# The preparing block of a two-layer kernel is merged into its linear attention

## The chip, the cores and the metric

The kernel runs on one core of one Trainium2 chip. The metric is the device time of one execution in microseconds; the median of several is compared. TensorE (PE in the rows; PEld its weight loads), VectorE (DVE), ScalarE (ACT), GpSimd (POOL) and SyncE (SP, whose queue starts nearly all DMA transfers) run their own instruction streams and meet through semaphores. SBUF is the on-chip memory, PSUM the accumulators that TensorE writes.

## The reference, cut to what matters

Two layers on x (32 batches of 56 rows, 256 wide) with a context of 32 batches of 1500 rows. The change touches the first step, a linear attention with 16 heads; the mixture of experts, the softmax attention over the same context and the quantized network behind it stay as they are.

```python
def _layernorm(x, axis=-1, eps=1e-05):
    m = jnp.mean(x, axis=axis, keepdims=True)
    v = jnp.var(x, axis=axis, keepdims=True)
    return (x - m) / jnp.sqrt(v + eps)
...
        q = query @ Wq.T
        gate = jax.nn.sigmoid(query @ Wg.T + bg)
        kvp = kv @ Wkv.T
        k, v = jnp.split(kvp, 2, axis=-1)
        q = _feature_map(q.reshape(B, L, H, hd).transpose(0, 2, 1, 3))
        k = _feature_map(k.reshape(B, S, H, hd).transpose(0, 2, 1, 3))
        v = v.reshape(B, S, H, hd).transpose(0, 2, 1, 3)
        kv_summary = jnp.einsum('bhsd,bhse->bhde', k, v)
        k_sum = k.sum(axis=-2)
        z = 1.0 / (jnp.einsum('bhld,bhd->bhl', q, k_sum)[..., None] + EPS)
        attn = jnp.einsum('bhld,bhde->bhle', q, kv_summary) * z
        attn = attn.transpose(0, 2, 1, 3).reshape(B, L, D)
        out = attn * gate @ Wo.T
...
    x = x + _L0_xattn_ref(_layernorm(x, axis=-1), ctx_2048, L0_xattn_Wq, L0_xattn_Wg, L0_xattn_bg, L0_xattn_Wkv, L0_xattn_Wo)
```

The feature map is x + 1 for positive x and exp(x) otherwise.

## The kernel before

**Order of the program.** `build` calls `prepare`, `linear_attention`, `route`, `experts` and `attention_and_network`, each one or more blocks. At the end of a block all engines meet (line 57 or 199 in the trace), so none begins the next before the last has finished.

**`prepare` (lines 55 to 181).** SyncE fetches the five 256 x 256 weights (queries, gates, keys, values, output; L91), x (L96), the gates' bias (L98), the context of batches 0 and 1 (L36, L37) and the three weights of the last network (L105 to L107), in this order on one queue. GpSimd makes the identity, the head mask and constants. TensorE turns each weight (L151, four transposes each), ScalarE copies four of them out of PSUM (L160), VectorE splits the keys' weight into a high and a low half (L172, L174). VectorE takes mean and variance of x's 16 tiles (L189, L192), ScalarE the root (L162), VectorE the reciprocal (L181).

**`linear_attention` (lines 197 to 608).** Batches go in 16 pairs p; a batch's context is 12 rows on each of 125 partitions. A pair has 12 steps j of two such rows, six steps for each batch. In each step the order written by hand is, on TensorE: transpose the rows of step j + 3 (`transpose_context`, L303), multiply those of step j + 2 by the keys' weight in three products of halves (`keys`, 12 matmuls), add the outer product of key features and rows of step j (`key_sums`, 12 matmuls). ScalarE makes the high halves (`context_high` L430, `feature_high` L451, `row_high` L443) and the exponential (`key_exp` L435); VectorE the low halves (`context_low` L516, `feature_low` L531) and the features (`feature` L523, L525); GpSimd the rows' low half (`row_low` L283). At steps 6 to 11 the pair's queries and gates and the first batch's summary are worked in: ScalarE copies the sums (`copy_sums` L457) and, once TensorE has transposed them (`sums_transpose` L338), copies them again (`copy_sumsT` L461); TensorE makes the summary at step 7 (`summary` L346); VectorE normalizes x (`norm` L564) and masks the summary (`spread_summary`). The second batch's part comes in the next pair's steps 0 to 5. SyncE fetches batches 2p and 2p + 1 into the same two buffers as soon as the pair before has used them (L36, L37). It begins the block by clearing `prepare`'s semaphores.

In pair 0 the body is written out, later pairs but the last are a loop:

```python
            body(0, True, False)
            with eng.Fori(1, NP - 1) as p:
                body(p, False, False)
            body(NP - 1, False, True)
```

The functions that the diff touches:

## Time and profile before

| | us |
|---|---|
| median of 3 runs (lowest, highest) | 1626.22 (1625.19, 1627.24) |
| the profiled execution, its own time | 1625.58 |
| its span, first to last instruction | 1623.8 |
| TensorE busy in the span | 1483.5 (91%) |
| VectorE, ScalarE, GpSimd busy | 1262.0, 924.0, 563.7 |
| moved by DMA | 190.18 MB, mean 117 GB/s |

A row of the timeline gives start and duration in us, engine, line, operation, output and input; in brackets how long the engine stood idle before it, and what released it. A row of busy times gives the window, its length, and for each engine the busy time and the count of instructions, then the TensorE clock that was granted, the share of the DMA engines and GB/s.

### The profile page before, as it was taken

How to read it: one execution, taken by the hardware profiler on the slowest of the kernel's cores; microseconds unless marked ns; L12 is line 12 of the kernel's file. 1: busy time of each engine (PE TensorE's matmuls, PEld its weight loads, DVE VectorE, ACT ScalarE, POOL GpSimd, SP SyncE). 2: the span in 40 equal slices, each digit the busy share in tenths (PEclk: the TensorE clock that was granted, in tenths of full speed). 3: DMA queues.
4: the chain of work that ended last, by engine and by line, in shares of the span. 5: the costliest groups of instructions: out<-in, count | busy, mean ns of one | idle time of the engine just before them, and what ended most of it. 6: DMA issues, size and time to landing. Idle time of an engine off the chain costs nothing. (4 is left out here: it accounts for less than half of the span.)

```text
span 1623.8 us, 35806 instructions
## 1 busy us (share of the span) xinstructions
PE 1483.5 (91%) x11911; PEld 1323.1 (81%) x11911; DVE 1262.0 (78%) x2910; ACT 924.0 (57%) x1961; POOL 563.7 (35%) x862
## 2 busy tenths in 40 slices
PE   3999999999999999999844999999996899999995
PEld 2999999999999999999733999999994555555562
DVE  3787777878777878777687999999973677777775
ACT  2666566656666666666443777777763444444441
POOL 1333333333333333333253444444433333333321
PEclk9999999999999999999955999999998999999997
DMA  9212212212212222222025576776764666667630
GB/s 206 77 40 76 75 38 76 76 42 71 76 43 71 76 57 56 76 63 51 1 64 197 187 241 206 230 220 218 231 173 113 146 162 161 158 179 179 165 97 9
DMA packets 79863, 190.18 MB, mean 117 GB/s; under 512 B 7347, under 2 KB 55819, under 8 KB 75819
## 3 DMA queue, kind: packets, MB, share of 16 engines
q1 hardware_dynamic: 70555, 174.43, 38.5%
q0 software_dynamic: 3552, 9.70, 3.0%
q10 hardware_dynamic: 5712, 5.51, 1.0%
q8 instruction: 22, 0.36, 0.1%
q14 instruction: 22, 0.18, 0.0%
HBM read 180.18 MB, written 9.44 MB: 117 GB/s over the span
## 5 line engine op out<-in xcount | busy, mean ns | idle before, releaser
L283 POOL TENSOR_TENSOR ctx_lo<-ctx_first,ctx_hi 125x512 fp32r<-125x512 f32 x192 | 241.2, 1257 | 549.6 <-ACT ctx_hi L443 549.6
L50 PE MATMUL ps_g<-ctx_hi,fk_hi 125*128 125x258 f32 x768 | 219.4, 286 | 18.7 <-DVE fk_lo L531 18.7
L50 PE MATMUL ps_k<-wk_hi,cT_hi 128*125 128x256 f32 x768 | 232.4, 303 | 0.6 <-DVE cT_lo L516 0.6
L52 PE MATMUL ps_g<-ctx_hi,fk_lo 125*128 125x258 f32 x768 | 217.3, 283 | 0.0
L51 PE MATMUL ps_k<-wk_lo,cT_hi 128*125 128x256 f32 x768 | 216.9, 282 | 0.0
L51 PE MATMUL ps_g<-ctx_lo,fk_hi 125*128 125x258 f32 x768 | 216.9, 282 | 0.0
L52 PE MATMUL ps_k<-wk_hi,cT_lo 128*125 128x256 f32 x768 | 216.0, 281 | 0.0
L516 DVE TENSOR_TENSOR cT_lo<-ps_t,cT_hi 128x500 fp32r<-128x500 f32 x192 | 129.4, 674 | 100.1 <-ACT cT_hi L430 100.1
L451 ACT ACTIVATE fk_hi<-fk 125x512 fp32r<-125x512 f32 x192 | 121.6, 633 | 122.2 <-DVE fk L525 122.1
L1031 POOL CAST wo_hi<-wo 128x256 fp32r<-128x256 f32 x231 | 109.9, 480 | 174.4 <-PE ps_h L52 174.3
L430 ACT ACTIVATE cT_hi<-ps_t 128x500 fp32r<-128x500 f32 x192 | 112.9, 588 | 91.6 <-PE ps_t L303 89.7
L50 PEld LDWEIGHTS ps_g<-ctx_hi,fk_hi 125*128 125x128 f32 x768 | 145.1, 189 | 22.0 <-DVE fk_lo L531 22.0
L1147 ACT ACTIVATE ex_h<-ps_h,bias 128x256 f32<-128x256 f32 x231 | 109.9, 476 | 74.5 <-PE ps_h L52 68.8
L51 PEld LDWEIGHTS ps_g<-ctx_lo,fk_hi 125*128 125x128 f32 x768 | 145.8, 190 | 0.0
L1600 ACT ACTIVATE ctxT<-c_ps_t 128x500 f32<-128x500 f32 x147 | 84.6, 586 | 106.8 <-PE c_ps_t L1440 105.8
L52 PEld LDWEIGHTS ps_g<-ctx_hi,fk_lo 125*128 125x128 f32 x768 | 145.3, 189 | 0.0
L50 PEld LDWEIGHTS ps_k<-wk_hi,cT_hi 128*125 128x125 f32 x768 | 143.8, 187 | 0.9 <-DVE cT_lo L516 0.9
L51 PEld LDWEIGHTS ps_k<-wk_lo,cT_hi 128*125 128x125 f32 x768 | 144.2, 188 | 0.0
L52 PEld LDWEIGHTS ps_k<-wk_hi,cT_lo 128*125 128x125 f32 x768 | 144.0, 187 | 0.0
L525 DVE SCALAR_TENSOR_TENSOR fk<-ps_k,ek 125x512 f32<-125x512 f32 x192 | 132.8, 692 | 6.6
L531 DVE TENSOR_TENSOR fk_lo<-fk,fk_hi 125x512 fp32r<-125x512 f32 x192 | 130.9, 682 | 8.0 <-ACT fk_hi L451 0.7
L303 PE MATMUL ps_t<-ident,ctx_first 125*128 125x125 f32 x768 | 115.0, 273 | 21.1 <-PEq L57 20.5
(305 smaller groups left out, 4201.6 us busy)
## 6 DMA issues: line engine op xcount, KB each, us to landing
ctx_first<-in_ctx SPq DMA_DIRECT2D x32, 1344.0 KB
wi<-in_L_ffn_Wi SPq DMA_DIRECT2D x21, 1408.0 KB, 7.6
wo<-in_L_ffn_Wo SPq DMA_DIRECT2D x21, 1408.0 KB, 9.2
ctx_second<-in_ctx SPq DMA_DIRECT2D x24, 896.0 KB
c_ctx<-in_ctx SPq DMA_DIRECT2D x24, 896.0 KB
rows_out<-ex_y ACTq DMA_DIRECT2D x21, 256.0 KB, 7.6
ctx_first<-in_ctx SPq DMA_DIRECT2D x32, 156.0 KB
c_mask<-in_mask_BxS_bk SPq DMA_DIRECT2D x32, 93.8 KB, 6.6
```

The costliest lines, as they stand in the source:

```text
L50: nc.tensor.matmul(out, lhs[0], rhs[0], start=start, stop=False)
L51: nc.tensor.matmul(out, lhs[0], rhs[1], start=False, stop=False)
L52: return nc.tensor.matmul(out, lhs[1], rhs[0], start=False, stop=stop)
L283: nc.gpsimd.tensor_tensor(mem["ctx_lo"][:, j % 3, :, 0:D], rows(j), mem["ctx_hi"][:, j % 3, :, 0:D], ALU.subtract).then_inc(clo_done, 1)
L303: last = nc.tensor.transpose(t_view(j)[:, c, k, :], ctx_in[h][:, c0 + c, k * P:(k + 1) * P], mem["ident"][0:SP_, 0:SP_])
L430: nc.scalar.activation(cT_hi[:, j % 2], t_view(j), ACT.Copy).then_inc(hi_done, 1)
L451: nc.scalar.activation(fk_hi[:, j % 2], fk[:, j % 2], ACT.Copy).then_inc(fhi_done, 1)
L516: nc.vector.tensor_tensor(cT_lo[:, j % 2], t_view(j), cT_hi[:, j % 2], ALU.subtract).then_inc(lo_done, 1)
L525: nc.vector.scalar_tensor_tensor(fk[:, j % 2], k_view(j), 0.0, ek[:, j % 2], ALU.max, ALU.add)\
L531: nc.vector.tensor_tensor(fk_lo[:, j % 2], fk[:, j % 2], fk_hi[:, j % 2], ALU.subtract).then_inc(flo_done, 1)
L1031: nc.gpsimd.tensor_copy(wo_hi[:, j, :], wo[u % 2][:, j, :]).then_inc(wo_hi_done, 1)
L1147: nc.scalar.activation(h[:, bank(par, j), :], ps_h[bank(par, j)][:, 0:UR], ACT.Gelu, bias=bias[par][:, j:j + 1])\
```

## The change

`prepare` and its block are gone; its work stands in `linear_attention`. SyncE fetches batch 0 in three parts of four rows a partition, the keys' weight behind the first part; then the values' and queries' weights, batch 1, x, the gates' and output's weights, the bias and the last network's weights. Waits for batch 0 go by its parts (`wait_context`). TensorE turns the keys' weight ahead of step 0, into the sums' PSUM bank, and the others behind steps 1, 2 and 5 (`W_AT`), into two banks not yet in use. VectorE takes the row statistics in steps 4 to 6 (`STATS_AT`) and the variances at step 7, where ScalarE takes the root. ScalarE loads the exponential's table ahead of everything, with an activation that nobody reads. GpSimd clears the whole of x alone and makes the constants for routing after pair 0. Now 52 semaphores are cleared, in `route`, behind its ninth transfer. The diff, cut to its core:

```diff
+            mem["spent"].append(ctx.enter_context(nc.semaphore(name)))
+            return mem["spent"][-1]
...
+        W_SRC = [dram["L0_xattn_Wkv"][0:D], dram["L0_xattn_Wkv"][D:2 * D], dram["L0_xattn_Wq"], dram["L0_xattn_Wg"],
+                 dram["L0_xattn_Wo"]]
+        W_DST = [None, mem["wvT"], mem["wqT"], mem["wgT"], mem["woT"]]
+        W_AT = {1: (1,), 2: (2,), 5: (3, 4)}
+        STATS_AT = {4: range(0, 5), 5: range(5, 10), 6: range(10, NP)}
...
+        def w_view(i):
+
+            if i == 0:
+                return ps_g[:, 0, :].rearrange("p (c d) -> p c d", c=DC)
+            return x_view if i % 2 == 1 else ps_y[:, :].rearrange("p (c d) -> p c d", c=DC)
...
+        def wait_context(eng, p, j):
+
+            h = j // NJ
+            if isinstance(p, int) and p == 0 and h == 0:
+                if j in (0, 2):
+                    eng.wait_ge(first_part[j // 2], 32)
+                elif j == 4:
+                    eng.wait_ge(ctx_loaded[0], 32)
+            elif j % NJ == 0:
+                eng.wait_ge(ctx_loaded[h], p * 32 + 32)
...
         def _(sp):
-            for s in mem["spent"]:
-                sp.sem_clear(s)
+            def load_weight(i):
+                sp.dma_start(w_nat[:, i], W_SRC[i].rearrange("(k p) d -> p k d", p=P)).then_inc(w_loaded[i], 16)
+
+            rows0 = dram["ctx_2048"][0].rearrange("(p c) d -> p c d", c=SC)
+            for m in range(3):
+                c, done = slice(4 * m, 4 * m + 4), (first_part[0], first_part[1], ctx_loaded[0])[m]
+                sp.dma_start(ctx_in[0][0:DMA_ROWS, c, :], rows0[0:DMA_ROWS, c, :]).then_inc(done, 16)
+                sp.dma_start(ctx_in[0][DMA_ROWS:SP_, c, :], rows0[DMA_ROWS:SP_, c, :]).then_inc(done, 16)
+                if m == 0:
+                    load_weight(0)
+            load_weight(1)
+            load_weight(2)
+            load_batch(sp, ctx_in[1], dram["ctx_2048"][1], ctx_loaded[1])
+            sp.wait_ge(x_zeroed, 1)
+            xv = dram["x"].rearrange("(t h) l d -> h l t d", h=2)
+            for h in range(2):
+                sp.dma_start(mem["xs"][h * HALF:h * HALF + L, :], xv[h]).then_inc(x_loaded, 16)
+            load_weight(3)
+            load_weight(4)
+            with nc.allow_non_contiguous_dma(reason="256 words"):
+                sp.dma_start(bg_in[:, :], dram["L0_xattn_bg"].rearrange("(k p) -> p k", p=P)).then_inc(bg_loaded, 16)
+            for i, name in enumerate(("L1_ffn_w1", "L1_ffn_w2")):
+                sp.wait_ge(w_zeroed, i + 1)
+                v = mem["w_in"][i][:, :].rearrange("p (j d) -> p j d", d=D)
+                sp.dma_start(v[:, 0:FULL, :], dram[name][0:FULL * P].rearrange("(j p) d -> p j d", p=P)).then_inc(mem["w_loaded"], 16)
+                sp.dma_start(v[0:F2 - FULL * P, FULL, :], dram[name][FULL * P:F2]).then_inc(mem["w_loaded"], 16)
+            sp.dma_start(mem["w_in"][2][:, 0:DC * F2].rearrange("p (k h) -> p k h", k=DC),
+                         dram["L1_ffn_w3"].rearrange("(k p) h -> p k h", p=P)).then_inc(mem["w_loaded"], 16)
...
-            over_pairs(pool, body)
...
+            nc.gpsimd.memset(mem["xs"][:, :, :], 0.0).then_inc(x_zeroed, 1)
...
+            body(0, True, False)
...
+            with pool.Fori(1, NP - 1) as p:
+                body(p, False, False)
...
+            def turn_weight(i):
+                pe.wait_ge(w_loaded[i], 16)
+                if i >= 3:
+                    pe.wait_ge(w_copied, i - 2)
+                for k in range(DC):
+                    for c in range(DC):
+                        last = nc.tensor.transpose(w_view(i)[:, c, k * P:(k + 1) * P], w_nat[:, i, k, c * P:(c + 1) * P],
+                                                   mem["ident"][:, :])
+                last.then_inc(w_turned, 1)
...
                     key_sums(p, j)
+                    if first:
+                        for i in W_AT.get(j, ()):
+                            turn_weight(i)
...
-                        if not first:
+                        if first:
+                            pe.wait_ge(w_copied, 4)
+                        else:
                             pe.wait_ge(x_ready, p)
...
-            for j in range(AHEAD_T):
-                transpose_context(0, j)
+            pe.wait_ge(ident_ready, 1)
+            transpose_context(0, 0)
+            turn_weight(0)
+            transpose_context(0, 1)
+            transpose_context(0, 2)
+            pe.wait_ge(ones_ready, 3)
             for j in range(AHEAD_K):
                 keys(0, j)
             over_pairs(pe, body)
...
+            def copy_weight(i):
+                act.wait_ge(w_turned, i + 1)
+                nc.scalar.activation(W_DST[i][:, :, :], w_view(i), ACT.Copy).then_inc(w_copied, 1)
+
             def body(p, first, last):
                 for j in range(JP):
+                    if first:
+                        for i in W_AT.get(j - 1, ()):
+                            copy_weight(i)
+                        if j == NJ + 1:
+                            act.wait_ge(stats_ready, 1)
+                            nc.scalar.activation(var_eps[:, :], var_eps[:, :], ACT.Sqrt).then_inc(root_ready, 1)
...
+            act.wait_ge(slot_zeroed, 1)
+            nc.scalar.activation(mem["wait_slot"][:, 1:2], mem["wait_slot"][:, 2:3], ACT.Exp)
...
+            def row_statistics(tiles_):
+                dve.wait_ge(x_loaded, 32)
+                for t in tiles_:
+                    nc.vector.bn_stats(bn[:, t, :], mem["xs"][:, t, :]).then_inc(stats_step, 1)
+
+            def row_scales():
+                dve.wait_ge(stats_step, NP)
+                for t in range(NP):
+                    last = nc.vector.bn_aggr(mem["mean_var"][:, t, :], bn[:, t, :])
+                last.then_inc(stats_step, 1)
+                dve.wait_ge(stats_step, NP + 1)
+                nc.vector.tensor_scalar(var_eps[:, :], mem["mean_var"][:, :, 1], LN_EPS, None, ALU.add).then_inc(stats_ready, 1)
+                dve.wait_ge(bg_loaded, 16)
+                nc.vector.tensor_scalar(mem["half_bg"][:, :], bg_in[:, :], 0.5, None, ALU.mult).then_inc(half_ready, 1)
+
...
+                    if first and j == NJ + 1:
+                        row_scales()
...
+                    if first and j in STATS_AT:
+                        row_statistics(STATS_AT[j])
                     if j == NJ + 1:
+                        if first:
+                            dve.wait_ge(root_ready, 1)
+                            nc.vector.reciprocal(mem["rstd"][:, :], var_eps[:, :]).then_inc(stats_step, 1)
+                            dve.wait_ge(stats_step, NP + 2)
                         norm(p)
...
+            dve.wait_ge(w_turned, 1)
+            nc.vector.tensor_copy(mem["wk_hi"][:, :, :], w_view(0)).then_inc(wk_high, 1)
+            dve.wait_ge(wk_high, 1)
+            nc.vector.tensor_tensor(mem["wk_lo"][:, :, :], w_view(0), mem["wk_hi"][:, :, :], ALU.subtract)
...
+            for s in mem["spent"]:
+                sp.sem_clear(s)
...
-            prepare(nc, mem, dram)
```

How the rows move. TensorE at the start of the program, before (ps_w and w_nat are the weights' PSUM tile and their rows in SBUF, ps_t the turned context, ps_k the keys):

```order
L142 UNCONDITIONAL_BRANCH
L151 MATMUL ps_w<-ident,w_nat 128x128 x20
L57 UNCONDITIONAL_BRANCH
L292 UNCONDITIONAL_BRANCH
L303 MATMUL ps_t<-ident,ctx_first 128x125 x12
L50 MATMUL ps_k<-wk_hi,cT_hi 125x256
```

and now:

```order
L248 UNCONDITIONAL_BRANCH
L258 MATMUL ps_t<-ident,ctx_first 128x125 x4
L295 MATMUL ps_g<-ident,w_nat 128x128 x4
L258 MATMUL ps_t<-ident,ctx_first 128x125 x8
L50 MATMUL ps_k<-wk_hi,cT_hi 125x256
```

Of the twenty transposes of weights four are left ahead of the first key matmul, behind the first four of the context, and the branch at the block's end is gone.

ScalarE from step 6 of the first pair on (gsum are the sums, gsumT their transpose, cT the turned context, fk the key features, ek the exponentials), before:

```order
L457 ACTIVATE gsum<-ps_g 128x516
L430 ACTIVATE cT_hi<-ps_t 128x500
L451 ACTIVATE fk_hi<-fk 125x512
L435 ACTIVATE ek<-ps_k 125x512
L443 ACTIVATE ctx_hi<-ctx_first 125x2x256
L461 ACTIVATE gsumT<-ps_x 128x512
L430 ACTIVATE cT_hi<-ps_t 128x500
L451 ACTIVATE fk_hi<-fk 125x512
L435 ACTIVATE ek<-ps_k 125x512
```

and now:

```order
L453 ACTIVATE wgT<-ps_x 128x512
L453 ACTIVATE woT<-ps_y 128x512
L430 ACTIVATE gsum<-ps_g 128x516
L404 ACTIVATE cT_hi<-ps_t 128x500
L424 ACTIVATE fk_hi<-fk 125x512
L409 ACTIVATE ek<-ps_k 125x512
L416 ACTIVATE ctx_hi<-ctx_first 125x2x256
L462 ACT_TABLE_LOAD
L462 ACTIVATE var_eps<-var_eps 128x16
L434 ACTIVATE gsumT<-ps_x 128x512
L404 ACTIVATE cT_hi<-ps_t 128x500
L424 ACTIVATE fk_hi<-fk 125x512
```

Two copies of weights came ahead of the sums' copy, and the root with its table load ahead of the copy of the transposed sums; a second table load follows ahead of the next exponential.

## Rows read from the trace of the kernel before

**Rows 1.** The page: head line.
```profile
span 1623.8 us, 35806 instructions
```

**Rows 2.** Busy time by stretch of the first 79 us; the second line names the columns.
```profile
core 0: us, PE busy (x) PEld busy (x) DVE busy (x) ACT busy (x) POOL busy (x), PEclk, DMA share, GB/s
0.00:31.00 31.00, 5.00 (x20) 3.84 (x20) 10.38 (x42) 5.17 (x7) 5.29 (x28) 1.00 0.96 201
41.00:79.00 38.00, 38.00 (x327) 38.00 (x326) 27.14 (x51) 26.06 (x49) 12.17 (x11) 1.00 0.26 65
```

**Rows 3.** Timeline, SyncE's queue (start, duration): the first block's last issues.
```profile
15.68 14.31 SPq L106 DMA_DIRECT2D w_in<-in_L_ffn_w  x1
30.03 0.59 SPq L107 DMA_DIRECT2D w_in<-in_L_ffn_w  x1
```

**Rows 4.** Timeline, TensorE's restart after the barrier.
```profile
31.07 1.90 PE L303 MATMUL ps_t<-ident,ctx_first 125*128 125x125 f32 x8 [20.51 <-PEq L57]
```

**Rows 5.** Timeline of the first block: keys' and values' weights, the low half.
```profile
6.76 1.97 PE L151 MATMUL ps_w<-ident,w_nat 128*128 128x128 f32 x8 [1.15 <-DMA w_nat<-in_L_xattn_Wkv]
8.63 0.69 DVE L174 TENSOR_TENSOR wk_lo<-ps_w,wk_hi 128x512 fp32r<-128x512 f32 x1
```

**Rows 6.** Timeline, TensorE: third transposed piece of rows, first key matmul.
```profile
33.53 1.10 PE L303 MATMUL ps_t<-ident,ctx_first 125*128 125x125 f32 x4 [0.56 <-DVE cT_lo L516]
34.28 0.56 PE L50 MATMUL ps_k<-wk_hi,cT_hi 128*125 128x256 f32 x1
```

**Rows 7.** Busy time by stretch: key matmuls before and after the clock's rise.
```profile
34.64:36.77 2.13, 2.13 (x11) 2.13 (x11) 0.00 (x0) 0.26 (x1) 0.00 (x0) 1.00 1.05 288
36.92:38.21 1.29, 1.29 (x13) 1.29 (x12) 0.43 (x1) 1.08 (x2) 0.00 (x0) 1.00 0.96 295
```

**Rows 8.** Timeline, TensorE, steps 6 to 9 of the first pair.
```profile
62.26 0.60 PE L338 MATMUL ps_x<-ident,gsum 128*128 128x128 f32 x4
62.70 0.59 PE L303 MATMUL ps_t<-ident,ctx_first 125*128 125x125 f32 x4
...
65.98 1.05 PE L346 MATMUL ps_x<-wvT,gsumT 128*128 128x128 f32 x8
...
70.41 0.59 PE L303 MATMUL ps_t<-ident,ctx_first 125*128 125x125 f32 x4
```

**Rows 9.** Timeline, VectorE: the row statistics of the first block.
```profile
21.00 2.71 DVE L189 BATCH_NORM_STATS2 bn<-xs 128x6 f32<-128x256 f32 x8 [4.10 <-DMA xs<-in_x]
23.74 1.17 DVE L192 BATCH_NORM_AGGREGATE mean_var<-bn 128x2 f32<-128x6 f32 x16
...
25.40 0.25 DVE L181 RECIPROCAL rstd<-var_eps 128x16 f32<-128x16 f32 x1 [0.21 <-ACT var_eps L162]
```

**Rows 10.** Busy time in one step (step 4 to 5) of the first pair.
```profile
51.76:55.05 3.29, 3.29 (x30) 3.29 (x29) 2.40 (x4) 2.23 (x5) 1.19 (x1) 1.00 0.25 45
```

**Rows 11.** Timeline, VectorE: steps 4 and 7 of the first pair.
```profile
53.62 0.68 DVE L516 TENSOR_TENSOR cT_lo<-ps_t,cT_hi 128x500 fp32r<-128x500 f32 x1 [0.70 <-ACT cT_hi L430]
...
61.64 0.43 DVE L523 TENSOR_SCALAR ek<-ek 125x512 f32<-125x512 f32 x1
```

**Rows 12.** Timeline, ScalarE: the sums' copy of step 7, and a later table load.
```profile
62.90 0.60 ACT L461 ACTIVATE gsumT<-ps_x 128x512 f32<-128x512 f32 x1 [0.77 <-PE ps_x L338]
...
878.12 1.28 ACT L1138 ACT_TABLE_LOAD   x1
879.41 0.20 ACT L1138 ACTIVATE wait_slot<-ident 128x1 f32<-128x1 f32 x1
```

**Rows 13.** Busy time by stretch: the end of the first stream of transfers.
```profile
40.00:42.00 2.00, 2.00 (x19) 2.00 (x18) 1.91 (x4) 1.14 (x4) 0.00 (x0) 1.00 0.13 52
```

**Rows 14.** Timeline, SyncE's queue: batch 2's fetch, and in the route block.
```profile
53.72 0.36 SPq L36 DMA_DIRECT2D ctx_first<-in_ctx  x1
...
817.84 0.39 SPq L694 DMA_DIRECT2D bi_rows<-in_L_ffn_bi  x1
838.14 0.38 SPq L696 DMA_DIRECT2D rows_in<-r_xn  x1
```

More of the change, by code:

```diff
@@ L184, in row_statistics @@
-def row_statistics(nc, dve, rows, bn, mean_var, step, loaded, parts):
-    for n, tiles_ in enumerate(parts):
-        dve.wait_ge(loaded[n], 32)
-        for t in range(NP)[tiles_]:
-            nc.vector.bn_stats(bn[:, t, :], rows[:, t, :]).then_inc(step, 1)
-    dve.wait_ge(step, NP)
-    for t in range(NP):
-        last = nc.vector.bn_aggr(mean_var[:, t, :], bn[:, t, :])
-    last.then_inc(step, 1)
-    dve.wait_ge(step, NP + 1)
 def linear_attention(nc, mem, dram):
@@ new lines, in _ @@
+            pool.wait_ge(mask_steps, 3)
+            nc.gpsimd.affine_select(out=hm, in_=hm, compare_op=ALU.is_ge, fill=0.0, base=HD - 1,
+                                    pattern=[[HD, P // HD], [0, HD]], channel_multiplier=-1).then_inc(mask_steps, 1)
+            for i in range(2):
+                nc.gpsimd.memset(mem["w_in"][i][:, FULL * D:FJ * D], 0.0).then_inc(w_zeroed, 1)
+            body(0, True, False)
+            pool.wait_ge(ident_ready, 1)
+            nc.gpsimd.tensor_copy(mem["ident_b"][:, :], mem["ident"][:, :])
@@ new lines, in _ @@
+            nc.gpsimd.memset(mem["ones"][:, :], 1.0).then_inc(mask_steps, 1)
+            pool.wait_ge(mask_steps, 5)
+            nc.gpsimd.affine_select(out=mem["before"][:, :], in_=mem["ones"][:, :], compare_op=ALU.is_gt, fill=0.0,
+                                    base=0, pattern=[[1, P]], channel_multiplier=-1)
+            nc.gpsimd.iota(mem["iota_e"][:, :], [[1, E_]], base=0, channel_multiplier=0, allow_small_or_imprecise_dtypes=True)
+            nc.gpsimd.iota(mem["iota_t"][:, :], [[1, FT * UB]], base=0, channel_multiplier=0, allow_small_or_imprecise_dtypes=True)
@@ L438, in row_high @@
                 p, j = p + j // JP, j % JP
[L439 to L440 removed]
+                wait_context(act, p, j)
                 if not (isinstance(p, int) and p == 0 and j < 3):
@@ L468, in query_gate_exps @@
             def query_gate_exps(p):
+                if isinstance(p, int) and p == 0:
+                    act.wait_ge(half_ready, 1)
                 act.wait_ge(qg_done, p + 1)
@@ L533, in spread_summary @@
             def spread_summary(b):
+                if isinstance(b, int) and b == 0:
+                    dve.wait_ge(mask_steps, 4)
                 dve.wait_ge(kv_done, b + 1)
```

157 lines of the change are left out of this document (36 added, 121 removed).

## The prediction, written before the changed kernel ran

> **What bounds the kernel now.** I read the head line and the busy times by stretch first, then the timeline of the first block, then the first pair step by step. The span is 1623.8 us [rows 1]. From 41 to 79 us TensorE is busy 38.00 of 38.00 us, so the attention's pairs are bound by TensorE; in the first 31 us it is busy 5.00 us, while the DMA engines show a share of 0.96 and 201 GB/s [rows 2]. Whatever time the change can win lies in those 31 us, and whatever it adds to TensorE's queue inside the first pair is paid in full.
>
> What ends the head is no transfer that the first pair needs. SyncE holds one issue of the last network's weights for 14.31 us and issues the last at 30.03 for 0.59 us [rows 3]; only then does it reach the block's end, where all engines meet, and TensorE, idle for 20.51 us, transposes batch 0 at 31.07 [rows 4]. By then batch 0 lies in SBUF: it starts at once.
>
> **The head.** The sum runs to the first key matmul, at 34.28 before [rows 6]; step 0 to 11 below are the first pair's. In the new order the keys' weight is third in the ring, behind 0.50 MB of batch 0's first third. Before, 0.52 MB (queries', gates') stood ahead of it and TensorE took it at 6.76 [rows 5]. I use that moment. Behind it: four transposes, half of the eight that take 1.97 us, 0.98 [rows 5]; high and low half on VectorE, 0.69 each [rows 5], with the handovers 1.45; the low half of the first turned context, 0.68 as in the rows of that form [rows 11]; then TensorE's third transposition, 0.75 from its start to the first key matmul [rows 6]. With 0.1 for handovers, 6.76 + 0.98 + 1.45 + 0.68 + 0.75 + 0.1 = 10.7, and 34.28 - 10.7 = **23.6 us saved**. Bounds: the weight could land up to 1.5 us earlier (nothing in front of it but 4 KB rows) or 2 us later, when it shares the ring with the second third. So 21.6 to 25.1.
>
> The clock belongs to this term. Before, ten key matmuls begin in 2.13 us from 34.64 (0.213 each, 256 columns: the 1.2 GHz level) and eleven in 1.29 us from 36.92 (0.117: the 2.4 GHz level), though the clock column says 1.00 in both [rows 7]. The rise came 2.5 us after the first key matmul. I assume the same lag. If it comes right at the start, 12 matmuls win 0.096 each, 1.2 us; if it comes 3 us later, 3 x 0.45 = 1.4 us are lost; a change of these sizes lies inside the bounds above. Nothing else moves here: the identity and the three memsets of ones are ready far ahead, and the exponential's table load now runs in the idle start.
>
> **TensorE's additions in the first pair.** Four more weights are turned behind steps 1, 2 and 5: 16 transposes. Four such take 0.44 us from the start of the first to the next instruction [rows 8], so 4 x 0.44 = 1.8 us, and TensorE has no idle time there [rows 2]: **+1.8**. They were free before, under the transfers.
>
> **VectorE's additions.** A step lasts 3.29 us and VectorE is busy 2.40 of it, so it has 0.89 us to spare [rows 10]. Steps 4 to 6 get the 16 row statistics, 2 x 2.71 = 5.42 us [rows 9]; three steps hide 2.67; it arrives 2.75 us late at step 7. There it aggregates, and the root follows: from 23.74 to the reciprocal at 25.40 is 1.66 us [rows 9], without a table load; the square root's load, 1.28 [rows 12], now stands on the path, as ScalarE waits for the variances first. VectorE started step 7 at 61.64 [rows 11]; on the old clock the root is then ready at 61.64 + 2.75 + 1.66 + 1.28 = 67.3, and the copy of the transposed sums, 0.60 [rows 12], queued behind it on ScalarE, ends at 67.9. TensorE's summary needs that copy; it stood at 65.98 [rows 8] and is pushed to 66.9 by the two weights turned after step 5. So TensorE waits **+1.0 us**. Queued behind the same ScalarE wait are the context's high half three steps ahead and the key features one ahead: those leads are a step or more, and hide a second load of 1.28 back to the exponential. Bounds: 0, if the lead of a step hides it all, and 2.8, if the late VectorE (2.75) passes on in full.
>
> On the table load a rule speaks against the change. In the trace a load of 1.28 us from 878.12 is followed by its first activation at 879.41 [rows 12], so a switch costs 1.28. The Trainium skill (ScalarE: Activation LUTs, What ACT_TABLE_LOAD costs) counts a drain of about 1.38 us with every switch, some 2.66 in all. By that rule two switches inside the first pair would cost 2.8 us more and the sum would be 1608.2; by the row it is 1605.4.
>
> **What costs nothing, and its cover.** x is now behind both batches. All first transfers end 0.1 MB into the stretch from 40 us (52 GB/s) [rows 13], about 40.4; 8.38 MB from 2.0 on is 218 GB/s. x's last byte is number 5.67 million: 2 + 26.0 = 28.0 us. Before, at 3.15 MB, that rule gives 16.4, yet the statistics' second half could start at 21.00 only [rows 9], 4.6 later, as x's rows are short. So x lands between 28.0 and 32.6. VectorE wants it in step 4, behind the row at 53.62 (0.6 us) [rows 11]: 54.2 - 23.6 + 0.9 = 31.5. It is hidden in most of that interval, and each microsecond beyond 31.5 is one lost.
>
> Batch 2 is asked for when the sixth low half is done, at 53.72 before [rows 14], now at 31.0, about when the ring has room again (30.03 before, [rows 3]). It comes behind the whole stream: 40.4 + 1.54 MB at 218 GB/s = 47.4. TensorE wants it at 70.41 [rows 8], now 70.41 - 23.6 + 1.8 + 1.0 = 49.6. Cover 2.2 us. ScalarE's copies of four weights (0.60 each) lie in its idle part, 3.29 - 2.23 a step [rows 10]; batch 1 ends with byte 3.86 million, at 19.7, and is wanted in step 3, four steps and a transposition ahead of 62.70 [rows 8]: 49.1, now 26.4. The 52 semaphores are now cleared in the route block, between the issue at 817.84 and the wait that ends at 838.14 [rows 14]: 19.9 us are there, 0.38 for each. GpSimd's index constants run behind its twelve subtractions of the pair, with 2.1 us free a step [rows 10].
>
> **The sum.** -23.6 + 1.8 + 1.0 = -20.8. The profiled execution took 1625.58 us, 1.8 beyond its span of 1623.8; that gives 1604.8, and the runs' median lies 0.64 above it: **1605.4 us**.
>
> **Rivals.** (1) *x is late.* For: its rows were 4.6 us behind the byte count before. Against: by the rows 32.6 is the latest. At 36.5, five lost: 1610.4. If the ring is not served in order and x comes with the stream's end at 40.4, nine are lost: 1614.3. (2) *Batch 2 is late*, as SyncE is still held in an issue: for, the 14.31 us [rows 3]; three beyond the cover, 1608.4. (3) *The statistics cost more*: VectorE's 2.75 us passes on in full (1.75 more than taken) and the second table load, 1.28, finds no cover: 1608.4. (4) *Slower:* TensorE's clock. The stream now feeds TensorE in portions, with pauses ahead of the weight, the halves and the first features. If these keep it at 1.2 GHz through the first pair, a step's 24 wide matmuls cost 24 x 0.096 = 2.3 us more and its transposes 0.4: 12 x 2.7 = 32, against 20.8 won: 1605.4 + 32 = **1637 us**. Each microsecond at 1.2 GHz loses (0.213 - 0.117) / 0.213 = 0.45, so it decides from 46 us of low clock on (20.8 / 0.45). For it: the first block's transposes, paused for transfers, ran at 0.24 us each throughout [rows 5]. Against: before, 2.5 us of key matmuls were followed by the rise [rows 7], and the new pair has no pause as long as the 20.51 us that preceded it [rows 4]. The Trainium skill has this pattern (TensorE: Matmul & The Clock Gate, HAM oscillation): waits for transfers between bursts bring the clock down again each time. (5) *No change:* the parts of batch 0 are not served first and the pair starts near 30 as before; against, the order of issue [rows 3] ruled the landings. 1625 to 1627.
>
> **How the numbers follow.** Forecast 0.62; x late 0.14 and x at the stream's end 0.04; batch 2 late 0.06; statistics 0.09; slower 0.03; no change 0.02. The lower end takes the weight 1.5 us earlier and no wait at the summary: 1605.4 - 2.5 = 1603. The upper end takes in late x up to eight lost, rivals 2 and 3: 1613.5. Over 0.2% faster (about what a measurement of this kernel can tell from no change): 0.95; within 0.02; slower 0.03.
>
> **What would show it.** Right: the first key matmul near 10.7; the statistics beginning in step 4 without a DMA wait; one idle of about 1 us on TensorE before the first summary, behind ScalarE's copy; first-stream end again near 40. Wrong: a DMA wait of x or batch 2 on VectorE or TensorE, matmuls of 0.213 pitch beyond 14 us, TensorE idle in steps 4 to 9 for more than 3 us together, or a gain much unlike the shift of the first key matmul less 2.8.

## The result, and the profile after

| | before | changed kernel |
|---|---|---|
| median of 4 runs (lowest, highest), us | 1626.72 (1625.19, 1627.24) | 1606.66 (1606.18, 1608.41) |
| the profiled execution, its own time | 1625.58 | 1606.29 |
| its span | 1623.8 | 1604.5 |

The ratio is 0.988, with a 95% interval from 0.9863 to 0.9897: 20.1 us less in the medians, 19.3 in the spans. 1605.4 was forecast, 1603.0 to 1613.5 was the range.

The head line of the page, which answers to [rows 1]:

```profile
span 1604.5 us, 35836 instructions
```

TensorE's timeline up to the first key matmul, for [rows 4, 6]:

```profile
5.43 1.06 PE L258 MATMUL ps_t<-ident,ctx_first 125*128 125x125 f32 x4 [5.43 <-DMA ctx_first<-in_ctx]
6.28 1.06 PE L295 MATMUL ps_g<-ident,w_nat 128*128 128x128 f32 x4
...
9.53 1.07 PE L258 MATMUL ps_t<-ident,ctx_first 125*128 125x125 f32 x4 [1.35 <-DVE cT_lo L503]
10.26 0.56 PE L50 MATMUL ps_k<-wk_hi,cT_hi 128*125 128x256 f32 x1
```

Batch 0's first third is there at 5.43 and the keys' weight by 6.28 at the latest, since TensorE turns it without a wait. The only other wait is for VectorE, which splits the weight (0.69 twice) and then the turned context. The first key matmul starts at 10.26, 24.0 us ahead of 34.28 [rows 6].

Busy times by stretch, with the columns of [rows 2]: the head, key matmuls on either side of the clock's rise, two slices at the end of the first stream of transfers, and the rest of the first pair.

```profile
0.00:11.00 11.00, 4.22 (x19) 3.87 (x20) 2.79 (x9) 3.81 (x6) 8.04 (x23) 1.00 0.89 228
41.00:42.00 1.00, 1.00 (x12) 1.00 (x10) 1.00 (x4) 0.98 (x3) 0.30 (x1) 1.00 0.94 229
42.00:43.00 1.00, 0.97 (x9) 0.76 (x7) 1.00 (x3) 0.93 (x1) 0.90 (x1) 1.00 0.26 49
43.00:79.00 36.00, 35.17 (x300) 34.97 (x301) 28.58 (x71) 24.11 (x46) 12.32 (x16) 1.00 0.17 46
10.62:12.75 2.13, 2.13 (x12) 2.13 (x12) 0.00 (x0) 0.00 (x0) 0.00 (x0) 1.00 1.07 295
13.60:14.50 0.90, 0.90 (x10) 0.90 (x10) 0.64 (x2) 0.67 (x2) 0.00 (x0) 1.00 0.98 287
```

The last two rows answer to [rows 7]: ten starts in 2.13 us (0.213 each, 1.2 GHz), then 0.117 to 0.12 each (2.4 GHz). The rise came 3.1 us after the first key matmul; before it came after 2.5. The second and third rows answer to [rows 13]: the stream now runs on to between 42 and 43, because batch 2 follows in it without a gap.

TensorE, steps 6 to 8 of the first pair, for [rows 8]:

```profile
36.81 0.59 PE L258 MATMUL ps_t<-ident,ctx_first 125*128 125x125 f32 x4
40.52 0.60 PE L303 MATMUL ps_x<-ident,gsum 128*128 128x128 f32 x4
40.96 0.59 PE L258 MATMUL ps_t<-ident,ctx_first 125*128 125x125 f32 x4
43.50 0.38 PE L50 MATMUL ps_g<-ctx_hi,fk_hi 125*128 125x258 f32 x1 [0.53 <-DVE fk_lo L518]
45.52 1.16 PE L311 MATMUL ps_x<-wvT,gsumT 128*128 128x128 f32 x8 [0.33 <-ACT gsumT L434]
46.52 0.59 PE L258 MATMUL ps_t<-ident,ctx_first 125*128 125x125 f32 x4
50.03 0.59 PE L258 MATMUL ps_t<-ident,ctx_first 125*128 125x125 f32 x4
```

Step 6 begins at 36.81 (before: 58.97), step 7 at 40.96, the summary at 45.52. From one step to the next they took 4.15 and 4.56; before 3.73 (58.97 to 62.70) and 3.28 (62.70 to 65.98). That is 0.42 and 1.28 more, and the summary itself took 1.00 in place of 0.89: 1.8 us of waiting, in three places. Step 8 begins at 46.52 and lasts 3.51. Before it began here and lasted 3.54 (to 70.41 [rows 8]):

```profile
66.87 0.59 PE L303 MATMUL ps_t<-ident,ctx_first 125*128 125x125 f32 x4
```

VectorE from step 4 to step 7, and GpSimd beside it, for [rows 9, 11]:

```profile
31.19 1.73 DVE L568 BATCH_NORM_STATS2 bn<-xs 128x6 f32<-128x256 f32 x5
32.83 1.50 DVE L518 TENSOR_TENSOR fk_lo<-fk,fk_hi 125x512 fp32r<-125x512 f32 x1
...
35.90 1.72 DVE L568 BATCH_NORM_STATS2 bn<-xs 128x6 f32<-128x256 f32 x5
37.53 1.36 DVE L518 TENSOR_TENSOR fk_lo<-fk,fk_hi 125x512 fp32r<-125x512 f32 x1
...
40.46 2.05 DVE L568 BATCH_NORM_STATS2 bn<-xs 128x6 f32<-128x256 f32 x6
42.42 1.02 DVE L518 TENSOR_TENSOR fk_lo<-fk,fk_hi 125x512 fp32r<-125x512 f32 x1
43.37 1.16 DVE L573 BATCH_NORM_AGGREGATE mean_var<-bn 128x2 f32<-128x6 f32 x16
```

```profile
32.59 1.19 POOL L207 TENSOR_TENSOR ctx_lo<-ctx_first,ctx_hi 125x512 fp32r<-125x512 f32 x1 [2.11 <-ACT ctx_hi L416]
37.15 1.19 POOL L207 TENSOR_TENSOR ctx_lo<-ctx_first,ctx_hi 125x512 fp32r<-125x512 f32 x1 [3.36 <-ACT ctx_hi L416]
41.70 1.20 POOL L207 TENSOR_TENSOR ctx_lo<-ctx_first,ctx_hi 125x512 fp32r<-125x512 f32 x1 [3.36 <-ACT ctx_hi L416]
```

The statistics begin at 31.19 with no wait for x. They cost 0.34 each, as before. What is new is the low feature part behind them: it takes 0.69 on average over the whole kernel, and here 1.50, 1.36 and 1.02. Each time GpSimd was already at work on its low context part, and VectorE's instruction ended 0.54 to 0.55 us after GpSimd's: 34.33 against 33.78, 38.89 against 38.34, 43.44 against 42.90. The three together are 1.8 us longer than three of 0.69.

ScalarE around the square root, for [rows 12]:

```profile
41.00 0.62 ACT L416 ACTIVATE ctx_hi<-ctx_first 125x512 fp32r<-125x512 f32 x1
41.64 1.28 ACT L462 ACT_TABLE_LOAD   x1
44.77 0.22 ACT L462 ACTIVATE var_eps<-var_eps 128x16 f32<-128x16 f32 x1 [1.84 <-DVE var_eps L576]
44.89 0.58 ACT L434 ACTIVATE gsumT<-ps_x 128x512 f32<-128x512 f32 x1
...
46.54 1.28 ACT L409 ACT_TABLE_LOAD   x1
47.83 0.60 ACT L409 ACTIVATE ek<-ps_k 125x512 f32<-125x512 f32 x1
```

The load for the square root runs at 41.64, before ScalarE waits 1.84 us for the variances, and is off the path. The exponential's load at 46.54 falls into step 8, which is no longer than before (3.51 against 3.54), so it is hidden too.

SyncE's queue, for [rows 3, 14]: x, a weight, batch 2.

```profile
5.89 5.33 SPq L184 DMA_DIRECT2D xs<-in_x  x2
11.26 6.97 SPq L169 DMA_DIRECT2D w_nat<-in_L_xattn_Wg  x1
...
30.66 0.37 SPq L36 DMA_DIRECT2D ctx_first<-in_ctx  x1
```

The queue is held in its issues here too (5.33, 6.97), but nothing that starts the first pair stands behind them any more.

### The profile page after: what moved, and what is told of

It reads as the page before. It is cut to its first block and busy times, and to the rows that moved or that the text cites. A ratio compares the mean times of both kernels' runs of the same rounds, so it can differ in the third digit from the quotient of the medians.

```text
span 1604.5 us, 35836 instructions
## 1 busy us (share of the span) xinstructions
PE 1483.1 (92%) x11911; PEld 1322.5 (82%) x11911; DVE 1261.1 (79%) x2910; ACT 923.7 (58%) x1962; POOL 566.4 (35%) x862
## 5 line engine op out<-in xcount | busy, mean ns | idle before, releaser
L50 PE MATMUL ps_g<-ctx_hi,fk_hi 125*128 125x258 f32 x768 | 220.3, 287 | 19.4 <-DVE fk_lo L518 19.3
L50 PE MATMUL ps_h<-ex_xT_hi,wi_hi 128*128 128x256 f32 x462 | 131.5, 285 | 2.1 <-DVE ex_xT_lo L1193 1.4
```

The costliest lines, as they stand in the source:

```text
L50: nc.tensor.matmul(out, lhs[0], rhs[0], start=start, stop=False)
```

## The experiments

Medians are of 4 runs, of 5 for e3 and of 11 for e1, e2 and e12; there is no e8. The medians of the kernel before beside them were 1625.26 (e1 to e4), 1625.01 (e5 to e9) and 1625.78 (e10 to e12), against 1626.72 beside the changed kernel. So the same kernel moves by 1.7 us from one set of runs to another, and smaller differences between medians of different sets say nothing; the ratios are each to the set's own kernel before. One table of the traces serves all of them: how many microseconds ahead of the trace of before each stands, at the first key matmul, at the first summary, where the row block begins (first r_xn on ScalarE), behind the expert block (last ex_h), at the first tile of the last stage (its first x from c_ps_r), and at the last store of x into xs.

| | first key matmul | summary | row block | experts' end | last stage, tile 1 | end | median us | ratio [95%] |
|---|---|---|---|---|---|---|---|---|
| changed kernel | 24.0 | 20.5 | 19.9 | 19.6 | 19.6 | 19.7 | 1606.66 | 0.988 [0.9863, 0.9897] |
| e1 | 4.5 | 4.4 | 4.4 | 3.5 | 3.7 | 3.8 | 1621.04 | 0.9977 [0.9966, 0.9988] |
| e2 | 7.1 | 3.5 | 2.9 | 2.9 | -0.6 | -0.4 | 1625.01 | 1.0002 [0.9991, 1.0013] |
| e12 (e2 again) | 6.2 | 2.6 | 2.1 | 2.6 | 4.4 | 4.3 | 1624.36 | 0.9992 [0.9983, 1.0001] |
| e3 | 23.4 | 10.0 | 9.2 | 9.0 | 8.5 | 8.7 | 1615.39 | 0.9944 [0.993, 0.9957] |
| e4 | 23.7 | 21.5 | 21.0 | 20.7 | 20.6 | 20.7 | 1605.45 | 0.9885 [0.9867, 0.9902] |
| e5 | 23.8 | 21.2 | 20.4 | 20.4 | 20.8 | 21.0 | 1606.13 | 0.9879 [0.9862, 0.9895] |
| e6 | 24.3 | 22.3 | 21.7 | 21.7 | 22.0 | 22.2 | 1604.58 | 0.9874 [0.9857, 0.989] |
| e7 | 24.1 | 20.5 | 18.9 | 18.8 | 18.1 | 18.3 | 1607.91 | 0.9893 [0.9876, 0.9909] |
| e9 | 24.9 | 21.9 | 20.7 | 21.0 | 18.7 | 18.8 | 1607.62 | 0.9888 [0.9871, 0.9904] |
| e10 | 25.0 | 23.6 | 23.0 | 23.2 | 23.6 | 23.7 | 1602.87 | 0.9857 [0.9842, 0.9872] |
| e11 | 24.9 | 23.5 | 22.9 | 22.8 | 22.0 | 22.2 | 1603.65 | 0.986 [0.9845, 0.9875] |

### e1: only the last network's fetches moved

The kernel before, with one edit:

```diff
 prepare, SyncE:
-            (five fetches of w_in, two of them behind a wait for GpSimd's zeros)
 linear attention, SyncE:
                 sp.sem_clear(s)
+            (five fetches of w_in, without these waits)
```

> The kernel before, with one edit: the three weights of the last network are fetched by SyncE at the head of the linear attention instead of the end of the preparing block. Theory (the block's end waited for SyncE's issues alone): the barrier moves from 31.0 us to the end of the row statistics, 25.65 in the trace of before, so the first transposition of the context starts at 25.7 to 26.5 (batch 0 must have landed), first key matmul near 29.2, total 1626.7 - 5 = 1621.5 us. Rival (the transfers themselves are the bound, the barrier only met them): first transposition stays at 30 to 31, within 1 us of the kernel before.

TensorE's timeline of e1:

```profile
26.57 1.93 PE L303 MATMUL ps_t<-ident,ctx_first 125*128 125x125 f32 x8 [16.51 <-DMA ctx_first<-in_ctx]
...
29.80 0.56 PE L50 MATMUL ps_k<-wk_hi,cT_hi 128*125 128x256 f32 x1
```

The releaser changes from TensorE's own queue behind the barrier [rows 4] to the transfer of batch 0. So what ended the head of the kernel before was SyncE's issues, and right behind them, 4.5 us earlier, batch 0's place in the ring. Both had to go. The first key matmul came 0.6 us later than expected (29.80 for 29.2), the median is 1621.04 for 1621.5. The opposite half, the new order of fetches with the barrier left in, was not run.

### e2 and e12: the changed kernel with the old order of fetches

```diff
+            for i in (2, 3, 0, 1, 4):
+                load_weight(i)
+            (x, bias, batch 0's parts, batch 1)
-            (batch 0's parts with load_weight(0) behind the first, load_weight(1), load_weight(2),
-             batch 1, x, load_weight(3), load_weight(4), bias)
```

> The changed kernel with the transfers in the old order (five weights, x, bias, both batches, the last network's weights), still in one block. Theory (the order of the ring decides when the first pair can start, the merged block alone does not): batch 0's first part now has 3.15 MB ahead of it, which had landed at 21.0 in the kernel before; first transposition near 22.5, first key matmul near 25.7, no wait for x, and a gain over the kernel before of 34.3 - 25.7 - 1.8 - 1.8 = 5 us: 1621.7 us. Rival (merging the blocks is what pays, since the engines run ahead by themselves): within 3 us of the changed kernel, 1607 to 1610.

The first key matmul, at 27.17, was 7.1 us ahead, and 3.5 were left at the summary: 3.6 went to the 16 transposes (1.7) and to VectorE's lateness (its low feature parts took 1.50, 1.35 and 1.02, as in the changed kernel). That is what theory took from there on; the first key matmul itself was expected at 25.7, since the 4.8 us from the first transposition (22.34) to it had been put at 3.2. The rest of the gain went 1150 us later: 2.9 ahead at the end of the experts, 0.6 behind at the first tile of the last stage. The same kernel was run again:

> The kernel of e2 (the changed kernel with the fetches in the old order) once more. In e2's trace the first summary, the queries and the start of the row block stood 3.5, 3.1 and 2.8 us ahead of the kernel before, and so did the expert block; the time was lost in the first tile of the last stage (3.0 ahead at 1228, 0.5 behind at 1265), where the granted clock from 1222 to 1262 was 0.75 in it and 0.83 in the kernel before. Theory A (the clock's state over that tile varies between executions of the same program): this trace has the first summary at 61.9 to 63.0 and the row block 2.3 to 3.5 ahead again, but from 1222 to 1262 another mean clock or another loss, between 1.5 and 4 us, of which this execution shows one; the median again lies between 1621.5 and 1626. Theory B (the loss is fixed by where this order puts the stages, so it belongs to the kernel): the same 3.4 to 3.6 us are lost between 1228 and 1265 at the same 0.75, and the median is 1624.5 to 1625.5.

Busy time from 1222 to 1262 us, in the kernel before, in e2 and in e12:

```profile
1222.00:1262.00 40.00, 27.12 (x164) 16.72 (x166) 18.66 (x41) 14.48 (x24) 14.68 (x24) 0.83 0.56 136
```

```profile
1222.00:1262.00 40.00, 29.55 (x159) 18.25 (x160) 19.25 (x41) 13.97 (x23) 15.30 (x24) 0.75 0.53 125
```

```profile
1222.00:1262.00 40.00, 32.32 (x194) 19.73 (x194) 21.83 (x49) 16.30 (x27) 15.57 (x24) 0.85 0.64 157
```

In e12 the same program did not lose 3.5 us there but gained 1.8, with a granted clock of 0.85 in place of 0.75. Theory B is refuted: the loss does not belong to the kernel, and the first tile of the last stage takes some microseconds more or less from one execution to the next. (Up to there e12 was a little behind what theory A allowed: the summary at 63.35 for 61.9 to 63.0, the row block 2.1 us ahead for 2.3 to 3.5.) That the clock is the cause is only in part borne out. Over the same 40 us of work, shifted by what each kernel had gained at the experts' end, the granted clock is 0.83 before (1222 to 1262), 0.74 in e2 (1219.1 to 1259.1) and 0.74 in e9 (1201 to 1241), which lost 2.3 us there, but 0.83 in e12 (1219.4 to 1259.4), which gained 1.8. The losses go with a low clock; for the gain no cause is shown. In the medians (11 runs each) the change without its new order is worth 0.3 us in e2 and 1.4 in e12, where the summary's place would give 2.6 to 3.5.

### e3: x behind everything

```diff
-            (two fetches of x, behind batch 1)
+            (two fetches of x, behind the last network's weights)
```

> The changed kernel with x fetched behind the last network's weights. It measures the cover of x. Theory (TensorE has a lead of less than a step over VectorE's statistics, so late x is paid one for one): the first statistics move from 31.2 us to about 39 to 40, TensorE waits 7 to 8 us more in steps 5 and 6, total 1606.7 + 7.5 = 1614 us. Rival (the leads of features and sums hide several us): 1609 to 1611.

VectorE's first statistics and TensorE's idle time in e3:

```profile
42.42 1.73 DVE L568 BATCH_NORM_STATS2 bn<-xs 128x6 f32<-128x256 f32 x5 [10.54 <-DMA xs<-in_x]
```

```profile
44.80 0.58 PE L50 MATMUL ps_g<-ctx_hi,fk_hi 125*128 125x258 f32 x1 [9.58 <-DVE fk_lo L518]
45.18 0.42 PE L51 MATMUL ps_g<-ctx_lo,fk_hi 125*128 125x258 f32 x1
```

x comes with the stream's end at 42.4, and VectorE, standing at it, takes the features with it. The loss, 8.7 us between the medians (10.2 if each is held against its own kernel before) and 10.5 at the summary, is more than the 7.5 expected. The second reason is in the last row: after an idle time of 9.58 us the wide matmuls take 0.42, at 1.2 GHz, until 47.5; some 2.7 us at 0.45 are 1.2 us. Here the low clock is a price on top of a pause. GpSimd was idle by then, and the first low feature part took 0.68; the next, beside GpSimd's subtraction at 47.55, took 1.33.

### e4: no statistics

```diff
-                for t in tiles_:
-                    nc.vector.bn_stats(bn[:, t, :], mem["xs"][:, t, :]).then_inc(stats_step, 1)
ahead of everything on VectorE (the waits that counted the statistics are adapted):
+            nc.vector.memset(bn[:, :, :], 1.0)
```

> The changed kernel without the 16 row statistics in steps 4 to 6; the aggregation works on constants, so mean and deviation of the first layer norm are left out of the computation. Theory (TensorE's 1.8 us of waits in steps 6 and 7 come from VectorE's lateness by the statistics): TensorE has no wait over 0.2 us in steps 4 to 8, step 6 and 7 take 3.3 to 3.7 us each, and the first summary moves from 45.5 to 43.7 us; total 1605 us, too close to the changed kernel for the times alone, so the rows decide. Rival (the root's chain through ScalarE with its table load causes the wait at step 7): step 7 still carries a wait of 1 us or more before the summary.

This kernel leaves mean and deviation out of the computation. Step 6 took 3.32 us and step 7 3.29, net of the turned sums, and the low feature parts 0.68 or 0.69: no wait is left. The 16 statistics and what they bring are the whole of TensorE's 1.8 us. At the summary it is only 1.0 us ahead of the changed kernel, since its first key matmul was 0.4 later and its clock rose over 5 us behind that, not 3.1.

### e5 and e6: the stretched subtraction

e5 puts the statistics behind the low feature part of their step; e6 leaves them ahead of it and holds GpSimd back instead.

```diff
 e5:
-                    if first and j in STATS_AT:
-                        row_statistics(STATS_AT[j])
                     if not (last and j + 1 >= JP):
                         feature_low(p, j + 1)
+                    if first and j in STATS_AT:
+                        row_statistics(STATS_AT[j])
 e6, GpSimd:
             def row_low(p, j):
+                if isinstance(p, int) and p == 0 and j in (6, 7, 8):
+                    pool.wait_ge(flo_done, j)
```

> The changed kernel with the row statistics of steps 4 to 6 placed behind the features' low half instead of ahead of it. Theory (VectorE's operation with two SBUF inputs, the low half, was stretched from 0.69 to 1.50, 1.36 and 1.02 us because GpSimd's subtraction ran at that moment; the statistics themselves were not): the low halves of steps 4 and 5 run ahead of GpSimd's subtraction and take 0.69 again, VectorE reaches step 7 about 1 to 1.5 us earlier, TensorE's waits in steps 6 and 7 fall from 1.8 to about 1 us, total 1606 us. Rival (an operation right behind the statistics is slow whatever it is): now the minimum of the next step takes 1.2 us or more, without GpSimd running, and nothing is gained.

> The changed kernel; in pair 0 GpSimd's subtractions 6, 7 and 8 wait for the features' low half of the same step on VectorE. Theory (the stretch is GpSimd holding what VectorE needs): the three low halves behind the statistics take 0.69 us and VectorE reaches step 7 1.8 us earlier; TensorE's waits fall to 0.5 to 1 us. Rival (the stretch belongs to the statistics before it): the low halves keep 1.0 to 1.5 us though GpSimd stands still, and TensorE waits as before or longer.

VectorE and GpSimd in e6:

```profile
30.90 1.72 DVE L570 BATCH_NORM_STATS2 bn<-xs 128x6 f32<-128x256 f32 x5
32.54 0.67 DVE L520 TENSOR_TENSOR fk_lo<-fk,fk_hi 125x512 fp32r<-125x512 f32 x1
```

```profile
33.29 1.32 POOL L209 TENSOR_TENSOR ctx_lo<-ctx_first,ctx_hi 125x512 fp32r<-125x512 f32 x1 [3.10 <-DVE fk_lo L520]
```

The same instruction in the same place behind the same statistics takes 0.67, 0.68 and 0.68 us once GpSimd waits for it (e5: 0.69 three times). Aggregation begins at 41.51 (changed kernel: 43.37; e5: 42.64). TensorE's steps 6 and 7 take 3.33 and 3.42 and its summary 0.99, waits of about 0.3 us together in place of 1.8; in e5 3.33 and 3.87, the last with 0.42 behind the sums' copy. So the 1.8 us of stretched instructions are GpSimd's doing, and 1.5 of them reach TensorE. The medians do not separate from the changed kernel's by their intervals (against its own kernel before e6 saves 20.4 us, e5 18.9, the changed kernel 20.1); the traces do.

### e7: no square root, no table loads

```diff
-    nc.scalar.activation(var_eps[:, :], var_eps[:, :], ACT.Sqrt)
+    nc.scalar.activation(var_eps[:, :], var_eps[:, :], ACT.Copy)
```

> The changed kernel with a copy in place of the square root, so both table loads of the first pair fall away; the root is left out of the computation. Theory (the trace: the first load ran while ScalarE waited for the variances, the second in its spare time): first summary within 0.3 us of 45.5. The prediction had the first load on the path: then the summary starts 1.0 to 1.3 us earlier.

ScalarE's former root, and TensorE's summary, in e7:

```profile
44.72 0.22 ACT L462 ACTIVATE var_eps<-var_eps 128x16 f32<-128x16 f32 x1 [3.14 <-DVE var_eps L576]
44.84 0.58 ACT L434 ACTIVATE gsumT<-ps_x 128x512 f32<-128x512 f32 x1
```

```profile
45.48 1.16 PE L311 MATMUL ps_x<-wvT,gsumT 128*128 128x128 f32 x8 [0.32 <-ACT gsumT L434]
```

ScalarE's wait for the variances grows from 1.84 to 3.14, by the load's 1.28, and the summary starts at 45.48 instead of 45.52. So the first load is hidden; that the second is, step 8 of the changed kernel shows.

Behind the summary e7 lost about a microsecond of its own, and the trace shows where 0.7 us of it went. Without the second load ScalarE's next high context part comes 1.5 us earlier (46.86, changed kernel: 48.33), GpSimd starts its subtraction at 47.56 instead of 49.03, and now it meets VectorE's masking, of which one instruction takes 1.03 in place of 0.28:

```profile
47.94 1.03 DVE L526 TENSOR_SCALAR ks<-head_mask,gsum 128x128 f32<-128x128 f32 x1
```

TensorE then waits 0.48 us for VectorE at 51.06, and step 9, up to the queries, takes 4.05 in place of 3.32.

### e9, e10, e11: the head's own chain

In the head VectorE splits the weight before it takes the low half of the turned context, and TensorE's third transposition waits 1.35 us for that. e9 swaps them; e10 is e9 with e5, e11 is e9 with e6.

```diff
             nc.vector.tensor_tensor(mem["wk_lo"]..., ALU.subtract)   (now with .then_inc(wk_high, 1))
-            context_low(0, 0)
 ahead of VectorE's wait for the turned weight:
+            context_low(0, 0)
             dve.wait_ge(w_turned, 1)
 TensorE, ahead of the keys:
+            pe.wait_ge(wk_high, 2)
```

> The changed kernel; VectorE makes the first turned context's low half ahead of the two halves of the keys' weight. Theory (the head is a chain of VectorE behind the turned weight, the data having landed): TensorE's third transposition moves up by 1.3 us and the first key matmul from 10.26 to about 9.3, the rise of the clock stays about 3 us behind it, and everything up to the summary moves by 0.9 us. Rival (the second third of batch 0 lands only at 9.5, by the rows before, so that the transposition waits for it): first key matmul not before 10.2. If the rise of the clock keeps its place at 13.4 instead, about half of the 0.9 us is lost again.

> Two edits of the changed kernel together: the row statistics behind the low feature part (e5), and the low context part of the first chunk ahead of the split of the keys' weight (e9). Theory (TensorE's waits in steps 6 to 8 are VectorE's lateness, the head is a chain of its own): the first key matmul at 9.3 to 9.6, steps 6 and 7 take 3.3 and 3.4 to 3.9, the first summary at 42.8 to 44.2 (1.3 to 2.7 before the changed kernel's 45.52); at the start of the row block 21 to 22.7 ahead of the kernel before. Rival (what the head gains is given back in the pair by the clock, which rises with the work and not with the start): the low clock lasts to 13 or later, and the summary is at 44.3 to 45. Median 1603.5 to 1606 by the theory, 1606 to 1607.5 by the rival; the first tile of the last stage adds or takes up to 3 us in one execution either way.

> GpSimd's low context parts of chunks 6 to 8 behind the low feature part of their step (e6), and the low context part of the first chunk ahead of the split of the keys' weight (e9). Theory: low feature parts of 0.67 to 0.70 us in all of steps 4 to 6, first key matmul at 9.3 to 9.6, steps 6 and 7 in 3.3 to 3.5, first summary at 42.6 to 43.8, start of the row block 21.5 to 23 ahead of the kernel before; the median 1602.5 to 1605. Rival (the clock gives the head's gain back): summary at 43.6 to 44.6, median 1604 to 1606.5.

TensorE's timeline of e10:

```profile
9.32 0.46 PE L50 MATMUL ps_k<-wk_hi,cT_hi 128*125 128x256 f32 x1
9.62 0.28 PE L51 MATMUL ps_k<-wk_lo,cT_hi 128*125 128x256 f32 x1
```

The 0.9 us show in all three: first key matmul at 9.37, 9.32 and 9.37, where the traces without the swap (changed kernel, e3 to e7) lie between 9.95 and 10.86. In e9 1.5 us were there at the summary, some 0.7 of them by an earlier rise of the clock (1.6 us after the first key matmul, not 3.1), and 2.3 were lost at the first tile of the last stage, as in e2; its median shows no gain. With the lateness of VectorE gone as well, the summary comes at 42.36 and 42.51, earlier than expected, since the clock stood at 2.4 GHz 0.3 and 1.6 us after the first key matmul. The rival, that the clock gives the head's gain back, is refuted for these two executions. e10 has the lowest time of all, 1602.87 us: in its trace 3.2 us under the changed kernel at the summary, of which the earlier clock is some 1.3 (2.8 us at 0.45), a matter of that execution. Against its own kernel before it saves 22.9 us where the changed kernel saves 20.1; the two intervals (up to 0.9872, and from 0.9863) overlap a little.

## Why the prediction was right, and where it was not

**What bounds the head: right.** It was the issue of the last network's weights and the barrier behind it; e1 takes that alone away and then finds batch 0's landing. The new order is what makes the rest of the gain: without it (e2, e12) the changed kernel is no faster than before, within 0.2%. What the new order would give with the barrier left in is not shown.

**The head, 23.6 forecast: 24.0 measured.** The keys' weight was there by 6.28, not 6.76. The handovers on VectorE are as the sum has them. The clock rose 3.1 us after the first key matmul where 2.5 was assumed: 0.3 us lost, of which a shorter wait for the turned rows (0.43 at 15.62, 0.63 before) gave 0.2 back.

**16 transposes, 1.8: right.** Each group of four took 0.43 to 0.44 (21.88 to 22.31, 25.61 to 26.04, 35.94 to 36.81 for two): 1.7.

**VectorE's additions, +1.0: measured +1.8, and the step behind it failed.** The prediction put the square root's table load on the path "as ScalarE waits for the variances first". It does not: the load ran at 41.64, 3.1 us ahead of the root, and e7 shows that it is worth nothing. That is 1.28 us too many. The trace of before could have told: its load for the same root runs at 11.21, 13.9 us ahead of the root that waits for the variances, which is why [rows 9] show none there.

```profile
11.21 1.28 ACT L162 ACT_TABLE_LOAD   x1
25.15 0.21 ACT L162 ACTIVATE var_eps<-var_eps 128x16 f32<-128x16 f32 x1 [12.66 <-DVE var_eps L177]
```

Against it, VectorE came later than forecast. On the clock of steps 4 and 5, which stand 23.0 us earlier than before, its aggregation at 43.37 is 66.4, 4.8 us behind 61.64 [rows 11] and not 2.75. The missing 2.0 are the three stretched subtractions, 1.8, and small handovers. With 4.8 and the load both, the wait would have been 3.1; two errors of opposite sign left 0.8, so that the term came out so near is in part luck. "One idle of about 1 us before the first summary" was wrong in kind too: it is three, and the largest is behind a feature's low part, with ScalarE's copy only the last. The bound of 2.8 held.

Sum at step 8: the head's 24.0 are 23.9 after the clock; 23.9 - 1.74 - 1.81 = 20.35, and the trace has 66.87 - 46.52 = 20.35.

**The table load's rule.** Both loads begin 0.02 us after the end of the instruction ahead of them (41.62, 46.52), and the exponential follows 1.29 us after the second began. The Trainium skill (ScalarE: Activation LUTs, What ACT_TABLE_LOAD costs) counts 1.38 us of drain more with each; the measurement decides. The exponential's load has it neither ahead of it nor behind it; at the root's load, ahead of it there is none, and one behind it could not be seen in the wait of 1.84 us.

**What was to cost nothing.** x: no wait in the statistics at 31.19, as forecast for 31.5; when x landed the trace does not show, but the gates' weight, behind x on the same queue, was issued at 11.26 and landed 18.3 us later, at 29.6, so x was most likely there by then. e3 shows what lateness would have cost. Batch 2: forecast for 47.4, behind the stream; it was over before 43, since the windows move 228 GB/s up to 31 and 256 from 31 to 41, where 218 was taken; 2.5 + 4.6 + 2.6 + 0.2 + 0.05 = 9.9 MB, the first stream's 8.38 and batch 2's 1.54. The term was zero either way; its cover was 7 us, not 2.2. The cleared semaphores and GpSimd's constants: nothing is lost between summary and row block that the later pairs do not explain; see below.

**What is not explained.** 20.3 us at the queries of the first pair have become 19.8 at those of the last, some 0.03 us a pair. All kernels with the new block lose 0.5 to 0.8 from summary to row block (e9 1.2; e7 1.6, of which 0.7 is the collision shown there), e1 none. The median stands 1.3 us above the forecast: 0.8 are the waits, 0.5 this drift, and the head's 0.4 the other way leave 0.4 that is no more than the spread of the runs.

**The rivals.** *Slower by the clock* had no part: TensorE was at the 2.4 GHz level from 13.5 us on, through the first pair. But the mechanism exists, in a small size: e3 pays 1.2 us after one pause. *x late* did not come; the price given for "x at the stream's end", 1614.3, was 1615.4 when e3 made it so. *Statistics cost more* is what partly came, 0.8 of its 3.0.

## What to carry to other kernels

Ask which queue the first work really waits for: here its data lay in SBUF for some 4.5 us (by e1) while SyncE was held in issues of weights that are needed much later, and they had themselves been fetched behind others that could wait. The order of fetches with the barrier behind them was worth 24 us at the first key matmul and 20 in the whole. When work is put into an engine's slack, look at which instruction it shifts and what runs on the other engines at its new time: the statistics themselves cost what the rows said, and the subtraction that they pushed beside GpSimd's cost 1.8 us more. And when a gain is under some microseconds, read it at the point in the trace where it is made; a later stage can hide it in one execution and add to it in the next.

## What the runs showed of the hardware

**VectorE and GpSimd.** A subtraction on VectorE of two tiles in SBUF (125x512, 0.69 us) that starts while GpSimd subtracts two tiles of its own (1.19 us) ends 0.55 us after GpSimd's: 1.50, 1.36 and 1.02 us. GpSimd's stays at 1.19 to 1.20 (1.32 in e6, where another instruction of VectorE had started 0.16 us ahead of it), and the row statistics that ran beside it at 41.70 at 0.34 each. Where GpSimd is made to start later, VectorE's is 0.67. The Trainium skill (SBUF — State Buffer, Who interferes with whom) has this: an instruction of VectorE with two inputs in SBUF contends with one of GpSimd that reads SBUF, for a port pair that both engines share; the pair is an exclusive lock, and the order of issue decides who blocks. The three stretched subtractions agree with it. So does the other order: late in the changed kernel's first pair VectorE's low feature part starts first and keeps its 0.69, GpSimd's subtraction takes 1.63, and VectorE's next instruction, else 0.42, takes 1.43:

```profile
58.26 0.69 DVE L518 TENSOR_TENSOR fk_lo<-fk,fk_hi 125x512 fp32r<-125x512 f32 x1
58.86 1.43 DVE L510 TENSOR_SCALAR ek<-ek 125x512 f32<-125x512 f32 x1
```

```profile
58.38 1.63 POOL L207 TENSOR_TENSOR ctx_lo<-ctx_first,ctx_hi 125x512 fp32r<-125x512 f32 x1 [1.99 <-ACT ctx_hi L416]
```

That next instruction has one tile in SBUF as its input and not two, as has the masking of e7 (0.28, there 1.03), so here the stretch is not limited to subtractions of two tiles.

**The clock's rise.** The first key matmuls begin at the 1.2 GHz level and the rise came between 0.3 us (e10) and more than 5 us (e4; 5.0 in e5) after the first, with 2.5 before, 3.1 in the changed kernel and 1.6 in e9 and e11; at 0.45 us per microsecond that alone spreads the start of the pair by 2 us. Nothing in the traces told beforehand which it would be.

**The first tile of the last stage** moved by -1.8 to +3.5 us against the trace of before, in two executions of one program. The mean granted clock over the same 40 us of work was 0.74 in the execution that lost 3.5 and 0.83, as before, in the one that gained 1.8: the loss goes with the clock, the gain is open.
